# Eight-layer hybrid model on one core: the first attention's parts loaded in two halves and in another order among the maxima, two stores of parts later, the shared expert's weights ahead of the others

## The chip, the cores and the metric

The kernel is one program on one core of a Trainium2 chip: eight layers over 2,048 tokens of width 128 (four sequences of 512). The metric is the device time of one execution in microseconds (us). The kernel before took 1633.0 us as the median of three runs, from 1631.04 to 1635.89.

## The reference

Every layer adds its result to `x` (2,048 x 128). The change touches the first attention and the mixture of experts that runs as the second and the fourth layer; the other layers (a recurrent mixer, a second attention, retention, another mixture of experts twice) stay as they are.

```python
# layer 1: attention with a decay by distance, 16 heads of 8
q, k, v = split(x_normed @ w_attn)
logw   = -log1p(softplus(decay_raw) * log1p(distance))
att    = softmax(q @ k.T / sqrt(8) + causal + logw)
x      = x + (att @ v) @ w_proj
# layers 2 and 4: 7 routed experts with a capacity, and 1 shared expert (512 wide)
h      = layernorm(x_normed, g, b)
top2   = top_k(h @ Wr, 2)                       # two experts for a token
routed = scatter(gate * W2[e](silu(h @ W1[e]) * (h @ W3[e])))   # first 366 tokens of an expert
shared = (silu(h @ W1s) * (h @ W3s)) @ W2s
x      = x + routed + shared
```

## The kernel before, in words

The program is written out by hand for each engine: every layer is one or more blocks, in a block each engine runs its own list in order, and semaphores join them. At a block's end all engines meet. All ordinary transfers are issued by SP (SyncE) in the order of its list; POOL issues those with indices.

**Opening** (`mixed_model`, line 2666 on). SP loads `x` in four pieces and then the identity matrix `ident`, and waits for `ident` at once; POOL fills two tiles meanwhile. The next block, `norm_transpose`, normalises the pieces of `x` on DVE (each waits for its piece, `came[b]`) and transposes them on PE with `ident`, while SP loads weights and constants.

**First attention** (`decay_heads`). Query and key of each sequence are cut by DVE into three bf16 parts (`split3`, lines 276 to 279) that together hold the f32 value. SP stores the parts of a sequence to DRAM (`send_parts`, line 2142, four transfers) and loads them back in another layout (`load_parts`, lines 2060 and 2062), so that one product sums six cross terms: `qs` and `ks` hold 48 rows for each of two heads. The six terms are three runs (`RUNS`) of 3, 2 and 1 query parts against one key part; a load of a run has four transfers: `qs` and `ks`, each for two heads. The `ks` transfer of a run repeats one key part 3, 2 or 1 times by a broadcast. `qs` and `ks` have two slots, for even and odd sequences.

The work then goes by 32 pairs of heads, eight for a sequence, in steps -5 to 32. In step p, PE makes the scores of pair p + 5 (line 2215 is the first of them) of which DVE takes the maxima (lines 2449 to 2454); and it makes the scores of pair p + 1 once more, transposed (`crossed_scores`, line 2243), now less the maximum. For that the maxima of two pairs (a group g, 16 in all) are cut into parts by POOL, transposed by PE, copied by ACT (`rows`, line 2372), and sent by SP into three more rows of `qs` (`send_maxima`, line 2135, six transfers). ACT takes exponentials, DVE and POOL multiply by a table `weight`, and PE multiplies by the values (line 2282). The table is made by ACT (lines 2355 and 2359) from `softplus`, which DVE adds up at line 2440 after all four cuts; POOL then masks it (line 2389).

SP's order in this block is: store parts of sequences 0 and 1; wait until those of sequence 0 have landed; load sequence 0 (twelve transfers); store parts of 2 and 3; wait for all stores; then group by group the maxima, with one run of the next sequence behind each of the groups 0, 1 and 2 (sequence 1), 4, 5 and 6 (sequence 2), 8, 9 and 10 (sequence 3).

```python
for g in range(GROUPS):
    send_maxima(g)
    for nb in range(1, B):
        run = g - GPB * (nb - 1)
        if run == 0 and nb >= 2:
            sp.wait_ge(crossed.sem, crossed.at(6 * A_PAIRS * (nb - 1)))
        if 0 <= run < len(RUNS):
            load_parts(sp, S, nb, run, qs, ks, parts_q, parts_k)
```

**Experts** (`ffn0`, `capacity_block`; layers 2 and 4). Beside the normalisation SP loads the weights of all eight experts, `Wg`, `Wu` and `Wd`, 2 MB each. PE then waits for all three (`pe.wait_ge(loaded, loaded_at)`, ahead of the first product of line 616), runs three quarters of the shared expert, counts the tokens of each expert by two products (lines 639 and 640, after the second f of the first quarter), on which DVE's routing goes on, and then runs the seven experts and the last shared quarter.

Of the kernel before, what the change touches and what calls it, by code (L numbers as in the profile page):

```python
# [12 lines left out]
P = 128  # L13
# [89 lines left out]
def norm_transpose(nc, S, X, xnT, ident, twice=False, gain=None, shift=None, xn=None, logits=None, Wr=None, load=None, pad=None, came=None, here=None):  # L103

    scale, offset = (1.0 + EPS, EPS * EPS) if twice else (1.0, EPS)
    with ExitStack() as ctx:  # L106
# [17 lines left out]
        def _(dve):  # L124

            own = Steps(dve, S["dve"])
            for step in range(B + 1):
                b, done = step, step - 1
                if b < B:
                    if came is not None:  # L130
                        dve.wait_ge(came[b].sem, came[b].at(16))
# [356 lines left out]
def capacity_block(nc, S, X, xn, xnT, lp, Wg, Wu, Wd, gb, rows_in, outbox, ident, C, loaded, loaded_at, clear_outbox, outbox_zeroed):  # L488
# [17 lines left out]
    with ExitStack() as ctx:  # L506
# [84 lines left out]
        def _(pe):  # L591
# [1462 lines left out]
def load_parts(sp, S, b, run, qs, ks, parts_q, parts_k):  # L2054

    loaded = S["loaded0"], S["loaded1"]
    first, many = RUNS[run]
    for e in range(2):
        rows = slice(64 * e + first * A_HD, 64 * e + (first + many) * A_HD)
        sp.dma_start(qs[rows, b % 2, :, :].rearrange("p h t -> p (h t)"),  # L2060
                     parts_q[b, e, 0:many, :, :].rearrange("c d n -> (c d) n")).then_inc(loaded[b % 2].sem, 16)
        sp.dma_start(ks[rows, b % 2, :, :].rearrange("p h t -> p (h t)"),
                     parts_k[b, e, run, :, :].unsqueeze(0).broadcast_to([many, A_HD, A_PAIRS * T])).then_inc(loaded[b % 2].sem, 16)
# [8 lines left out]
def decay_heads(nc, S, xnT, w, drow, softplus, V, qs, ks, parts_q, parts_k, log_dist, keep, weight, Y, C, ident):  # L2072
# [4 lines left out]
    with ExitStack() as ctx:  # L2077
# [20 lines left out]
        loaded = S["loaded0"], S["loaded1"]  # L2098
# [27 lines left out]
        def _(sp):  # L2126
# [22 lines left out]
            for run in range(len(RUNS)):  # L2149
                load_parts(sp, S, 0, run, qs, ks, parts_q, parts_k)  # L2150
            send_parts(2)
            send_parts(3)

            for half in cut_stored:
                sp.wait_ge(half.sem, half.at(PER_STORE * (B // 2)))
            for g in range(GROUPS):
                send_maxima(g)
                for nb in range(1, B):
                    run = g - GPB * (nb - 1)
                    if run == 0 and nb >= 2:  # L2160

                        sp.wait_ge(crossed.sem, crossed.at(6 * A_PAIRS * (nb - 1)))
                    if 0 <= run < len(RUNS):
                        load_parts(sp, S, nb, run, qs, ks, parts_q, parts_k)

        @block.tensor
        def _(pe):
# [23 lines left out]
            def scores(p, u):  # L2191
# [3 lines left out]
                if u == 0:  # L2195
                    if p % A_PAIRS == 0:
# [229 lines left out]
        def _(dve):  # L2426
# [12 lines left out]
            dve.wait_ge(expd0.sem, expd0.at(3))  # L2439
            nc.vector.tensor_tensor(softplus[:, :], softplus[:, :], dt[:, :], ALU.add).then_inc(expd0.sem, 1)  # L2440
# [54 lines left out]
    for half in loaded:  # L2495
        half.passed(PER_LOAD * (B // 2))
# [376 lines left out]
```

## Time and profile before

| | |
|---|---|
| median of 3 runs | 1633.0 us (1631.04 to 1635.89) |
| profiled execution, its own time | 1627.83 us |
| span of its trace | 1626.0 us |
| busy PE, DVE, ACT, POOL | 86%, 61%, 39%, 25% of the span |
| mean granted TensorE clock | 0.908 |
| moved by DMA | 72.48 MB, mean 45 GB/s |

Times within the trace count from the first instruction. The timeline names an engine, a line of the kernel, and what an instruction writes and reads; a bracket is the time that the engine stood idle before it and what ended that. "SPq" rows are SP's issues of transfers: their length is the time of issuing, not of moving the data.

### The profile page before, as it was taken

The page shows a single profiled execution, that of the slowest core. Times are in us where ns is not written, and L with a number is a line of the kernel's source. Part 1 is how long each engine was busy: PE and PEld are TensorE (multiplying, and loading weights), DVE is VectorE, ACT ScalarE, POOL GpSimd, SP SyncE. Part 2 cuts the span into 40 slices and gives each one's busy share as a digit, 9 for nine tenths or more (in the row PEclk, how much of TensorE's full clock was granted, in tenths as well). Part 3 has the DMA queues.
Part 4 walks back from the last instruction along what each step waited for, and adds up shares of the span by engine and source line. Part 5 has one row for each costly group of instructions (what it writes and reads, how often), then busy time and mean ns, then how long its engine had stood idle before and what let it go on. Part 6 is the DMA issues. An engine that isn't in the chain of part 4 may idle for free. (4 is left out here: it accounts for less than half of the span.)

```text
span 1626.0 us, 21744 instructions
## 1 busy us (share of the span) xinstructions
PE 1395.3 (86%) x7738; PEld 784.8 (48%) x7738; DVE 996.2 (61%) x1942; ACT 639.7 (39%) x1366; POOL 409.7 (25%) x424
## 2 busy tenths in 40 slices
PE   4388989799679959895899999998999888979998
PEld 2123333566423345563466666668344345653443
DVE  5478876552458956235798999863344566544444
ACT  3544545332134334221576777651422203214221
POOL 1233334155210004541434343410400001114000
PEclk9589999699889979897899999997999988959999
DMA  4301100501233232103111111102000020020000
GB/s 107 82 22 41 33 10 2 233 14 34 79 92 110 58 142 92 34 28 110 34 27 29 32 27 27 30 13 68 1 1 0 7 68 1 1 68 0 7 6 13
DMA packets 42118, 72.48 MB, mean 45 GB/s; under 512 B 10717, under 2 KB 23614, under 8 KB 40470
## 3 DMA queue, kind: packets, MB, share of 16 engines
q1 hardware_dynamic: 39330, 65.96, 13.3%
q0 software_dynamic: 2688, 5.21, 1.1%
q8 instruction: 59, 0.97, 0.2%
q14 instruction: 41, 0.34, 0.1%
HBM read 48.57 MB, written 14.29 MB: 39 GB/s over the span
## 5 line engine op out<-in xcount | busy, mean ns | idle before, releaser
L1888 ACT ACTIVATE prob<-sc,nmax 128x512 f32<-128x512 f32 (+3 forms) x256 | 131.6, 526 | 12.4 <-DVE nmax L1937 11.9
L1949 DVE TENSOR_SCALAR prob<-prob,inv 128x512 f32<-128x512 f32 (+3 forms) x256 | 127.4, 550 | 3.4
L2337 ACT ACTIVATE pt<-st 128x512 f32<-128x512 f32 (+1 forms) x192 | 90.2, 522 | 99.0 <-PE st L2248 73.1
L465 DVE TENSOR_TENSOR su<-sg,pu 128x512 f32<-128x512 f32 x78 | 53.6, 687 | 115.5 <-ACT sg L404 115.5
L1937 DVE TENSOR_REDUCE nmax<-sc 128x2 f32<-128x1024 f32 (+3 forms) x128 | 102.4, 820 | 33.7 <-PE sc L1839 32.9
L1898 ACT ACTIVATE probT<-tp 128x1024 f32<-128x1024 f32 (+1 forms) x96 | 84.7, 882 | 86.3 <-PE tp L1849 86.3
L340 PE MATMUL po<-hid,Wd 128*128 128x512 f32 x208 | 110.5, 613 | 7.6 <-DVE hid L469 7.6
L329 PE MATMUL pa<-xnT,Wg 128*128 (+1 forms) x208 | 108.4, 603 | 4.8 <-ACT su L392 4.1
L404 ACT ACTIVATE sg<-pa 128x512 f32<-128x512 f32 x78 | 46.6, 597 | 164.2 <-PE pg L333 164.2
L330 PE MATMUL pu<-xnT,Wu 128*128 (+1 forms) x208 | 107.6, 599 | 0.0
L693 ACT ACTIVATE sg<-pa 128x366 f32<-128x366 f32 (+1 forms) x88 | 45.8, 520 | 141.3 <-PE pu L617 141.3
L1835 PE MATMUL sc<-kT,qT 64*128 64x128 f32 (+3 forms) x512 | 96.4, 474 | 4.6 <-POOL qT L1918 4.5
L204 PE MATMUL tp<-ident,xn 128*128 128x128 f32 x128 | 35.5, 433 | 73.3 <-DVE xn L119 73.3
L2413 POOL TENSOR_TENSOR pt<-pt,weight 128x256 f32<-128x256 f32 x64 | 66.7, 1044 | 122.4 <-ACT pt L2337 122.3
L1849 PE MATMUL tp<-ident,prob 128*128 128x128 f32 x640 | 87.9, 276 | 6.8 <-DVE prob L1949 6.0
L2282 PE MATMUL ob<-pt,V 128*32 128x128 f32 (+3 forms) x512 | 91.3, 458 | 1.3 <-ACT o L2379 1.2
L1862 PE MATMUL ob<-probT,V 128*64 128x128 f32 x1280 | 90.9, 280 | 0.0
L805 DVE TENSOR_TENSOR hid<-sg,pu 128x366 f32<-128x366 f32 (+1 forms) x64 | 35.5, 555 | 85.0 <-ACT sg L693 85.0
L1862 PEld LDWEIGHTS ob<-probT,V 128*64 128x64 f32 x1280 | 67.9, 136 | 33.0 <-ACT probT L1898 22.0
L119 POOL TENSOR_SCALAR xn<-X,mv,rs 128x128 f32<-128x128 f32 x32 | 26.0, 813 | 219.6 <-SPq L106 152.1
L632 PEld LDWEIGHTS po<-Wd,hid 128*128 128x128 f32 (+1 forms) x592 | 70.4, 192 | 12.3 <-DVE hid L805 5.0
L1849 PEld LDWEIGHTS tp<-ident,prob 128*128 128x128 f32 x640 | 68.5, 141 | 15.9 <-DVE prob L1949 15.5
(347 smaller groups left out, 2829.1 us busy)
## 6 DMA issues: line engine op xcount, KB each, us to landing
vb<-v_rows SPq DMA_DIRECT2D x32, 256.0 KB, 5.1
shifted<-plain SPq DMA_DIRECT2D x128, 64.0 KB
Wg<-in_ff_wg SPq DMA_DIRECT2D x2, 2048.0 KB
Wu<-in_ff_wu SPq DMA_DIRECT2D x2, 2048.0 KB
Wd<-in_ff_wd SPq DMA_DIRECT2D x2, 2048.0 KB
outbox<-zeros SPq DMA_DIRECT2D x8, 512.0 KB, 5.6
back<-outbox SPq DMA_DIRECT2D x8, 512.0 KB, 5.8
rows_in<-xn SPq DMA_DIRECT2D x8, 256.0 KB, 4.3
```

The lines of the kernel that those rows point to most:

```text
L329: nc.tensor.matmul(pa[:, f % 2, :], Wg[:, cols], xnT[:, tok], start=True, stop=True)
L330: return nc.tensor.matmul(pu[:, f % 2, :], Wu[:, cols], xnT[:, tok], start=True, stop=True)
L340: nc.tensor.matmul(po[:, :], Wd[:, f, :], hid[:, f % 2, :], start=(f == 0), stop=(f == FT - 1)).then_inc(down.sem, 1)
L1835: nc.tensor.matmul(sc[:, s % 2, e, at:at + w], qT[rows, n % 3, qi * P:(qi + 1) * P], kT[rows, b, 0:w], start=(i == 0), stop=False)
L1849: ins = nc.tensor.transpose(tp[:, e, c:c + P], prob[:, s % 3, e, c:c + P], ident[:, :])
L1862: ins = nc.tensor.matmul(ob[e * M_HD:(e + 1) * M_HD, qi * P:(qi + 1) * P], V[:, b * TPB + kj, :], probT[:, s % 2, e, at + kj * P:at + (kj ...
L1888: ins = nc.scalar.activation(prob[:, s % 3, e, at:at + w], sc[:, s % 2, e, at:at + w], ACT.Exp, bias=nmax[:, s % 3, e, i:i + 1], accum_out ...
L1898: nc.scalar.activation(probT[:, s % 2, :, 0:w], tp[:, :, 0:w], ACT.Copy).then_inc(copied.sem, 1)
L1937: ins = nc.vector.tensor_reduce(nmax[:, s % 3, :, i], sc[:, s % 2, :, at:at + w], AX.X, ALU.max, negate=True)
L1949: ins = nc.vector.tensor_scalar(p, p, inv[:, s % 3, e, i:i + 1], None, ALU.mult)
L2282: ins = nc.tensor.matmul(ob[row:row + 32, kj * P:T], V[:, b * TPB + kj, h + e:h + e + 2, :].rearrange("p h c -> p (h c)"), pt[:, p % 2, e, ...
L2337: nc.scalar.activation(pt[:, p % 2, e, u * T:u * T + w], st[:, n % 3, 0:w], ACT.Exp).then_inc(expd.sem, 1)
```

## The change

Five edits:

- The load of sequence 0 is made in two halves of four pairs each (24 transfers of half the size). The first half counts on a semaphore of its own, and the scores of pair 0 wait for that, those of pair 4 for the second.
- The parts of sequences 2 and 3 are stored behind the maxima of groups 2 and 3. The wait for all stores goes; each load waits for the stores of its own sequence.
- For the later sequences two runs are loaded behind the first of their groups (0, 4, 8) and the third run behind the second (1, 5, 9).
- `softplus` is added up after the third cut.
- `ident` is loaded right behind the first piece of `x`; nothing waits for it in the opening block, and the first statistics of DVE wait for both. In `ffn0` the shared expert's columns of `Wg`, `Wu`, `Wd` are loaded first, by three transfers of 256 KB, and counted apart; PE waits for these ahead of its first product, and for the rest ahead of the first routed expert.

```diff
-def load_parts(sp, S, b, run, qs, ks, parts_q, parts_k):
+def load_parts(sp, done, b, run, qs, ks, parts_q, parts_k, lo=0, hi=A_PAIRS):
...
-        sp.dma_start(ks[rows, b % 2, :, :].rearrange("p h t -> p (h t)"),
-                     parts_k[b, e, run, :, :].unsqueeze(0).broadcast_to([many, A_HD, A_PAIRS * T])).then_inc(loaded[b % 2].sem, 16)
+        sp.dma_start(ks[rows, b % 2, lo:hi, :].rearrange("p h t -> p (h t)"),
+                     parts_k[b, e, run, :, lo * T:hi * T].unsqueeze(0).broadcast_to([many, A_HD, (hi - lo) * T])).then_inc(done.sem, 16)
...
             sp.wait_ge(cut_stored[0].sem, cut_stored[0].at(PER_STORE))
-            for run in range(len(RUNS)):
-                load_parts(sp, S, 0, run, qs, ks, parts_q, parts_k)
-            send_parts(2)
-            send_parts(3)
-            for half in cut_stored:
-                sp.wait_ge(half.sem, half.at(PER_STORE * (B // 2)))
+            for done, lo in ((ahead_half, 0), (loaded[0], A_PAIRS // 2)):
+                for run in range(len(RUNS)):
+                    load_parts(sp, done, 0, run, qs, ks, parts_q, parts_k, lo, lo + A_PAIRS // 2)
             for g in range(GROUPS):
                 send_maxima(g)
-                for nb in range(1, B):
-                    run = g - GPB * (nb - 1)
-                    if run == 0 and nb >= 2:
+                if g in (2, 3):
+                    send_parts(g)
+                nb, step = g // GPB + 1, g % GPB
+                if nb < B and step < 2:
+                    if step == 0:
+                        sp.wait_ge(cut_stored[nb % 2].sem, cut_stored[nb % 2].at(PER_STORE * (nb // 2 + 1)))
+                    if step == 0 and nb >= 2:
                         sp.wait_ge(crossed.sem, crossed.at(6 * A_PAIRS * (nb - 1)))
-                    if 0 <= run < len(RUNS):
-                        load_parts(sp, S, nb, run, qs, ks, parts_q, parts_k)
+                    for run in ((0, 1), (2,))[step]:
+                        load_parts(sp, loaded[nb % 2], nb, run, qs, ks, parts_q, parts_k)
...
-            pe.wait_ge(loaded, loaded_at)
+            pe.wait_ge(*shared_here)
             for j, (kind, i) in enumerate(jobs):
                 if kind == "expert" and i == 0:
+                    pe.wait_ge(*all_here)
...
-            for dst, src in ((Wg, D["ff0_wg"]), (Wu, D["ff0_wu"])):
-                sp.dma_start(dst[:, :], src).then_inc(big.sem, 16)
-            sp.dma_start(Wd[:, :, :], D["ff0_wd"]).then_inc(big.sem, 16)
+            for done, cols in ((first, slice(E * FF0_DIM, F)), (big, slice(0, E * FF0_DIM))):
+                tiles = slice(cols.start // P, cols.stop // P)
+                for dst, src in ((Wg, D["ff0_wg"]), (Wu, D["ff0_wu"])):
+                    sp.dma_start(dst[:, cols], src[:, cols]).then_inc(done.sem, 16)
+                sp.dma_start(Wd[:, tiles, :], D["ff0_wd"][:, tiles, :]).then_inc(done.sem, 16)
...
-                    sp.dma_start(ident[:, :], D["ident"]).then_inc(start, 16)
-                    sp.wait_ge(start, 16)
+                        if b == 0:
+                            sp.dma_start(ident[:, :], D["ident"]).then_inc(came[b].sem, 16)
```

SP's list where the load of sequence 0 ends, before (after the name comes the size of the tile's side, rows x elements):

```order
L2062 DMA ks<-parts_k 16x1x4096
L2060 DMA qs<-parts_q 8x4096
L2062 DMA ks<-parts_k 8x4096
L2060 DMA qs<-parts_q 8x4096
L2062 DMA ks<-parts_k 8x4096
L2142 DMA parts_q<-cut_433 64x3x512
L2142 DMA parts_k<-cut_433 64x3x512
```

and now, where its first half ends:

```order
L2062 DMA ks<-parts_k 16x1x2048
L2060 DMA qs<-parts_q 8x2048
L2062 DMA ks<-parts_k 8x2048
L2060 DMA qs<-parts_q 8x2048
L2062 DMA ks<-parts_k 8x2048
L2060 DMA qs<-parts_q 24x2048
L2062 DMA ks<-parts_k 24x1x2048
```

Rows are half as long, the second half stands where the stores of parts 2 and 3 stood, and those have moved back by three groups of maxima.

SP's list from the maxima of groups 3 and 4 (twelve transfers) on, where sequence 2 is loaded, before:

```order
L2135 DMA qs<-rows 1x8x128 x12
L2060 DMA qs<-parts_q 24x4096
L2062 DMA ks<-parts_k 24x1x4096
L2060 DMA qs<-parts_q 24x4096
L2062 DMA ks<-parts_k 24x1x4096
L2135 DMA qs<-rows 1x8x128 x6
L2060 DMA qs<-parts_q 16x4096
L2062 DMA ks<-parts_k 16x1x4096
L2060 DMA qs<-parts_q 16x4096
L2062 DMA ks<-parts_k 16x1x4096
L2135 DMA qs<-rows 1x8x128 x6
L2060 DMA qs<-parts_q 8x4096
```

and now, from the maxima of group 4 on:

```order
L2135 DMA qs<-rows 1x8x128 x6
L2060 DMA qs<-parts_q 24x4096
L2062 DMA ks<-parts_k 24x1x4096
L2060 DMA qs<-parts_q 24x4096
L2062 DMA ks<-parts_k 24x1x4096
L2060 DMA qs<-parts_q 16x4096
L2062 DMA ks<-parts_k 16x1x4096
L2060 DMA qs<-parts_q 16x4096
L2062 DMA ks<-parts_k 16x1x4096
L2135 DMA qs<-rows 1x8x128 x6
L2060 DMA qs<-parts_q 8x4096
L2062 DMA ks<-parts_k 8x4096
```

The second run (16 rows) has moved from behind the maxima of group 5 to ahead of them, and the third (8 rows) from behind those of group 6 to behind those of group 5.

DVE's list at the end of the cuts, before:

```order
L279 TENSOR_TENSOR cut_433<-rest_432,cut_433 128x2x512
L276 CAST cut_433<-qk 128x2x512
L277 TENSOR_TENSOR rest_432<-qk,cut_433 128x1024
L278 CAST cut_433<-rest_432 128x2x512
L279 TENSOR_TENSOR cut_433<-rest_432,cut_433 128x2x512
L2440 TENSOR_TENSOR softplus<-softplus,dt 128x16
```

and now (lines from here on are counted in the changed kernel; tile numbers differ by one):

```order
L279 TENSOR_TENSOR cut_432<-rest_431,cut_432 128x2x512
L2446 TENSOR_TENSOR softplus<-softplus,dt 128x16
L276 CAST cut_432<-qk 128x2x512
L277 TENSOR_TENSOR rest_431<-qk,cut_432 128x1024
L278 CAST cut_432<-rest_431 128x2x512
L279 TENSOR_TENSOR cut_432<-rest_431,cut_432 128x2x512
```

The sum for `softplus` has moved ahead of the fourth cut and of that cut's wait for a store.

## Rows read from the trace of the kernel before

**Rows 1.** PE's waits, the whole span: total us, times, longest us.

```profile
PE sc L2215 <- DMA ks<-parts_k: 34.7, 4, 22.3
...
PE pa L616 <- DMA Wd<-in_ff_wd: 9.1, 2, 4.9
```

**Rows 2.** SP's waits in the first 30 us, same columns.

```profile
SPq L2669 <- DMA ident<-in_ident: 3.9, 1, 3.9
```

**Rows 3.** Timeline of the opening: start, length in us, instruction.

```profile
2.88 0.51 SPq L2674 DMA_DIRECT2D ident<-in_ident  x1
4.52 0.95 POOL L2693 MEMSET zeros<- 128x1024 f32 x1
...
8.30 0.87 DVE L133 BATCH_NORM_STATS2 stats<-X 128x6 f32<-128x128 f32 x4 [8.30 <-PEq L2669]
```

**Rows 4.** Timeline, from the load of sequence 0 to the first maxima sent.

```profile
35.25 0.89 SPq L2060 DMA_DIRECT2D qs<-parts_q  x1
...
36.91 1.23 DVE L279 TENSOR_TENSOR cut<-rest,cut 128x1024 bf16<-128x1024 f32 x1
...
43.28 9.90 ACT L2355 ACTIVATE weight<-log_dist,softplus 128x512 f32<-128x512 f32 x16 [6.08 <-DVE softplus L2440]
...
55.53 0.61 PE L2215 MATMUL sc<-ks,qs 48*128 48x512 bf16 x2 [22.26 <-DMA ks<-parts_k]
...
61.81 1.28 ACT L2360 ACT_TABLE_LOAD   x1
...
67.42 0.27 ACT L2372 ACTIVATE rows<-sc 48x128 bf16<-48x128 bf16 x1 [4.32 <-PE sc L2319]
```

**Rows 5.** Stretches: busy us of five engines, PE clock, DMA share of 16 engines, GB/s.

```profile
33.00:36.00 3.00, 0.28 (x3) 0.08 (x1) 1.77 (x2) 2.95 (x6) 0.00 (x0) 0.99 0.82 179
...
76.00:81.00 5.00, 1.72 (x10) 0.47 (x8) 3.08 (x3) 0.94 (x3) 3.83 (x4) 0.50 0.18 72
82.00:84.00 2.00, 1.13 (x5) 0.32 (x5) 1.65 (x3) 1.16 (x3) 0.00 (x0) 0.50 0.00 0
91.50:95.00 3.50, 3.50 (x30) 1.09 (x28) 3.50 (x5) 1.48 (x3) 1.39 (x5) 1.00 0.13 51
103.00:108.00 5.00, 1.12 (x6) 0.42 (x8) 0.15 (x1) 0.87 (x2) 0.63 (x3) 0.62 0.11 15
140.00:142.00 2.00, 2.00 (x20) 0.80 (x16) 2.00 (x4) 1.01 (x3) 0.73 (x1) 1.00 0.02 3
```

**Rows 6.** Timeline of DVE: the first maxima of steps 2, 8, 10 and 26.

```profile
97.20 1.23 DVE L2449 TENSOR_REDUCE nmax<-sc 128x2 f32<-128x1024 f32 x1 [0.70 <-PE sc L2217]
...
138.36 1.23 DVE L2449 TENSOR_REDUCE nmax<-sc 128x2 f32<-128x1024 f32 x1 [0.70 <-PE sc L2217]
...
150.04 1.23 DVE L2449 TENSOR_REDUCE nmax<-sc 128x2 f32<-128x1024 f32 x1 [0.70 <-PE sc L2217]
...
256.09 1.23 DVE L2449 TENSOR_REDUCE nmax<-sc 128x2 f32<-128x1024 f32 x1 [0.70 <-PE sc L2217]
```

**Rows 7.** Timeline of SP and PE round the maxima of groups 1 and 5.

```profile
90.33 0.39 PE L2243 MATMUL st<-qs,ks 51*128 51x512 bf16 x2
...
130.29 0.29 SPq L2060 DMA_DIRECT2D qs<-parts_q  x1
...
137.68 4.10 SPq L2135 DMA_DIRECT2D qs<-rows  x6
...
143.45 0.39 PE L2243 MATMUL st<-qs,ks 51*128 51x512 bf16 x2
```

**Rows 8.** The page's DMA queues: packets, MB, share of 16 engines.

```profile
q1 hardware_dynamic: 39330, 65.96, 13.3%
```

**Rows 9.** Timeline at the start of the first expert layer.

```profile
309.31 2.23 SPq L544 DMA_DIRECT2D rows_in<-xn  x4
...
313.87 0.29 DVE L743 CAST ob<-o 128x256 bf16<-128x256 f32 x1
313.90 2.07 PE L616 MATMUL pa<-xnT,Wg 128*128 128x512 f32 x2 [4.87 <-DMA Wd<-in_ff_wd]
```

More of the change, by code:

```diff
@@ L485, in routed_experts, with capacity_block @@
         s.passed(B)
-def capacity_block(nc, S, X, xn, xnT, lp, Wg, Wu, Wd, gb, rows_in, outbox, ident, C, loaded, loaded_at, clear_outbox, outbox_zeroed):
+def capacity_block(nc, S, X, xn, xnT, lp, Wg, Wu, Wd, gb, rows_in, outbox, ident, C, shared_here, all_here, clear_outbox, outbox_zeroed):
     E, FT, CAP = FF0_EXPERTS, FF0_DIM // P, FF0_CAPACITY
@@ L2059, in load_parts @@
         rows = slice(64 * e + first * A_HD, 64 * e + (first + many) * A_HD)
-        sp.dma_start(qs[rows, b % 2, :, :].rearrange("p h t -> p (h t)"),
-                     parts_q[b, e, 0:many, :, :].rearrange("c d n -> (c d) n")).then_inc(loaded[b % 2].sem, 16)
-        sp.dma_start(ks[rows, b % 2, :, :].rearrange("p h t -> p (h t)"),
-                     parts_k[b, e, run, :, :].unsqueeze(0).broadcast_to([many, A_HD, A_PAIRS * T])).then_inc(loaded[b % 2].sem, 16)
+        sp.dma_start(qs[rows, b % 2, lo:hi, :].rearrange("p h t -> p (h t)"),
+                     parts_q[b, e, 0:many, :, lo * T:hi * T].rearrange("c d n -> (c d) n")).then_inc(done.sem, 16)
+        sp.dma_start(ks[rows, b % 2, lo:hi, :].rearrange("p h t -> p (h t)"),
+                     parts_k[b, e, run, :, lo * T:hi * T].unsqueeze(0).broadcast_to([many, A_HD, (hi - lo) * T])).then_inc(done.sem, 16)
 def divide(own, nc, y, d):
@@ L2195, in scores @@
                 if u == 0:
-                    if p % A_PAIRS == 0:
+                    if p == 0:
+                        pe.wait_ge(ahead_half.sem, ahead_half.at(PER_LOAD))
+                    elif p == A_PAIRS // 2:
+                        pe.wait_ge(loaded[0].sem, loaded[0].at(PER_LOAD))
+                    elif p % A_PAIRS == 0:
                         pe.wait_ge(loaded[batch(p) % 2].sem, loaded[batch(p) % 2].at(PER_LOAD * (batch(p) // 2 + 1)))
@@ L2438, in _ @@
                 dve.wait_ge(parts_cut.sem, parts_cut.at(b + 1))
-            dve.wait_ge(expd0.sem, expd0.at(3))
-            nc.vector.tensor_tensor(softplus[:, :], softplus[:, :], dt[:, :], ALU.add).then_inc(expd0.sem, 1)
+                if b == 2:
+                    dve.wait_ge(expd0.sem, expd0.at(3))
+                    nc.vector.tensor_tensor(softplus[:, :], softplus[:, :], dt[:, :], ALU.add).then_inc(expd0.sem, 1)
             def largest(p, u):
@@ L2539, in attention_decay @@
             big.passed(9 * 16)
-            for c in came:
-                c.passed(16)
+            for b, c in enumerate(came):
+                c.passed(32 if b == 0 else 16)
             decay_heads(nc, S, xnT, w, drow, softplus, V, qs, ks, parts_q, parts_k, log_dist, keep, weight, Y, C, ident)
@@ L2553, in ffn0 @@
         xn, xnT = room.sb("xn", [P, NT, P]), room.sb("xnT", [P, B * T])
-        small, big = S["small"], S["big"]
+        small, big, first = S["small"], S["big"], S["made"]
         def load(sp):
@@ L2566, in ffn0 @@
         small.passed(32)
-        capacity_block(nc, S, X, xn, xnT, lp, Wg, Wu, Wd, gb, D["rows_in"][turn], D["outbox"][turn], ident, C, big.sem, big.at(48),
+        capacity_block(nc, S, X, xn, xnT, lp, Wg, Wu, Wd, gb, D["rows_in"][turn], D["outbox"][turn], ident, C, (first.sem, first.at(48)), (big.sem, big.at(48)),
                        lambda sp: clear(sp, turn), D["zeroed"][turn])
         big.passed(48)
+        first.passed(48)
 def ffn1(nc, S, X, C, D, ident, store=None):
@@ L2697, in load_constants @@
                 sp.dma_start(C[name][:, :], D[name]).then_inc(start, 16)
-            sp.wait_ge(start, 16 * (1 + len(C)))
+            sp.wait_ge(start, 16 * len(C))
         def store(sp, c):
@@ L2709, in _ @@
                     for b in range(B):
-                        sp.wait_ge(came[b].sem, came[b].at(16))
-            for c in came:
-                c.passed(16)
+                        sp.wait_ge(came[b].sem, came[b].at(32 if b == 0 else 16))
+            for b, c in enumerate(came):
+                c.passed(32 if b == 0 else 16)
         steps = {3: recurrent, 5: attention_mqa, 7: retention}
```

6 lines of the change are left out of this document (3 added, 3 removed).

## The prediction

> **What bounds the kernel now.** PE is busy 86% of the span, so I looked for the places where it stands still. The list of PE's waits has two entries that the change speaks of: the scores wait four times, 34.7 us in all, for transfers of `ks`, once for 22.3 us; and the expert layers wait twice, 9.1 us, for weights [rows 1]. The three shorter waits for `ks` come to 12.4 us, 4.1 each.
>
> The opening has no PE row. There SP's waits name `ident`, 3.9 us [rows 2], and the timeline shows that DVE's first instruction comes at 8.30, though POOL's last fill ended at 5.47 (4.52 + 0.95) [rows 3].
>
> The timeline of the attention shows two chains that run towards the first maxima sent: the load of sequence 0, issued from 35.25, for which PE starts at 55.53; and ACT's table, which starts at 43.28 when DVE has added up `softplus`, and ends at 63.09 (61.81 + 1.28). ACT copies the first maxima at 67.42, so the load is the later chain by some 4 us [rows 4].
>
> How the transfers run is read from the stretches. The stores of parts (rows of 1 KB) move 179 GB/s at a share of 0.82 of 16 engines, 13.6 GB/s an engine, so 1 KB in 75 ns. The load of a first run (rows of 8 KB) ends at 72 GB/s with a share of 0.18: some three engines work, 25 GB/s each, 8 KB in 0.33 us. The second run ends with 0.13: two engines [rows 5]. A broadcast of three copies is thus drawn by three engines, of two copies by two: a long tail in a near-empty queue.
>
> In the steady loop DVE's first maxima of two steps lie 11.68 us apart (138.36 to 150.04). From step 2 to step 26 there are 158.89 us where twelve times 11.68 are 140.16: the three waits for later sequences cost **18.7 us**, 6.2 each [rows 6]. 4.1 of that is the wait itself; the rest goes with the clock, granted at 0.62 from 103 to 108, around the first such wait, where it is 1.00 in the steady stretches [rows 5].
>
> **The change, part by part.**
>
> *Opening.* DVE now starts when POOL is done and the engines have met. From the end of SP's wait for `ident` (2.88 + 0.51 + 3.9 = 7.29) to DVE's start were 1.0 us; from 5.47 that gives 6.5, so 1.8 us are saved. `ident` goes three issues of 0.5 us earlier and lands near 5.8, inside this [rows 2, 3]. If it is the later one after all, 1.5. **-1.8.**
>
> *Load of sequence 0 in halves.* A row of 4 KB, on the line through 1 KB in 75 ns and 8 KB in 0.33 us, takes 183 ns, 0.56 of a whole row [rows 5]. The load took 20.3 us from issue to use [rows 4]. Scaled as a whole, the first half is there 8.9 us earlier; if a fixed 4.4 us (issue and landing of `ident`, 0.51 + 3.9 [rows 2, 3]) does not shrink, 7.0. I take 8.0. The bounds: 10.1, if half the bytes take half the time, and 0, if a row costs the same at any length. The second half needs 8.9 us more and is due with pair 4, some 16 us after pair 0 (three pairs take the 11.9 us from 55.53 to 67.42 [rows 4]). What is late next is ACT: `softplus` now follows the third cut, which ends at 38.14, so the table starts 4.9 us earlier and is done at 58.2; the first copy of maxima is due at 59.4. Without that edit ACT would be free at 63.1 and take back 3.7 of the 8.0. **-8.0.**
>
> *Stores of parts 2 and 3, moved back.* Four issues of at most 0.9 us behind groups 2 and 3. SP has 11.7 us for a group and needs 4.1 for its maxima [rows 6, 7]; 768 KB at 179 GB/s are 4.3 us. Both are through before the next group, and before the load that reads them (groups 4 and 8). Nothing. If that room were gone, the maxima behind them would be late.
>
> *Runs of later sequences earlier.* The last run now leaves one group, 11.7 us, earlier. The wait was 4.1, so the load is in time by 7 us and the whole 18.7 goes, with the clock's part. **-18.7.**
>
> *What these loads now delay.* All of SP's transfers leave by one queue [rows 8]. Eight transfers go ahead of the maxima of groups 1, 5 and 9 instead of four. For sequence 2 the loads start at 130.29 and the first run is through by 140 (share 0.02 after that). The second run adds 16 rows of `ks` and two of `qs` on its fullest engines: 18 x 0.32 = 5.8 us, to about 145.5. SP still issues group 5's maxima at 137.68, but PE needs them at 143.45 [rows 5, 7]: **2.0 us** of waiting. Sequence 3 runs at the same distances. For sequence 1 the first run is through by 82 (share 0.00), plus 5.8 is 87.8, and PE needs the maxima only at 90.33 [rows 5, 7]: nothing. That the tails of both runs fall on the same engines follows from the first load: apart, its fullest engine would carry 26 rows (16 of a broadcast, ten others), 8.6 us; 20.3 needs the 42 rows of both (13.9 us, and 4.4 fixed). That the maxima pass through those engines no row shows, so the bounds are 0 and, should the clock fall as at the old waits, 2.0 + 2.1 each. I take 2.0, since one queue carries both. **+4.0** for the two.
>
> The Trainium skill, "DMA: Bandwidth & Descriptors", section "Why a DMA increments its semaphore by 16 and not by 1", says that such a transfer uses the largest number of engines, up to 16, that divides the slowest dimension of both sides, and always the lowest-numbered ones. By that rule the maxima (eight pieces each) go over engines 0 to 7 and stand behind the broadcasts on 0 and 1; the shares of 0.18 and 0.13 agree with it, and no row shows an engine's number. With the rule the sum stands, and maxima on other engines would make it 4.0 less.
>
> *Experts.* PE entered the block near 309.35 (SP's first row is at 309.31) and stood until 313.90: 4.5 us saved; the second layer's wait is 9.1 - 4.9 = 4.2, less the same entry, 3.9 [rows 1, 9]. The shared weights are an eighth of the bytes and first in the queue. DVE's choice of experts is ready at 314.2, 4.8 us after PE's new start, and PE has two pieces of four products each, in pairs of up to 2.07 us, before it counts: PE stays the later one, so routing moves with it. The experts' own weights land when they did, and are used only after three quarters of the shared expert. **-4.5 and -3.9.**
>
> *Sum:* -1.8 - 8.0 - 18.7 + 4.0 - 8.4 = **-32.9 us**. Against the profiled execution, 1627.8, that is 1594.9. The median of the runs stands 5.2 us above that execution; from it, 1633.0 - 32.9 = **1600.1**.
>
> **The rivals.**
>
> 1. *Maxima pass freely* (their engines are not the loads'): 4.0 less, 1596. For it: PE waited little for them so far. Against: one queue.
> 2. *Half a load takes as long as a whole.* Then PE starts at 55.5 as before: 8.0 more, 1608. For it: a 1 KB row runs at half the bytes a second of an 8 KB row [rows 5]. Against: the tail behind the last issue was moving rows at 25 GB/s an engine, which is bytes. The Trainium skill, same page, section "Rules for kernel authors", speaks for this rival: it asks to join small transfers, and says that under 64 KB one pays mostly overhead; halves of the third run are 32 KB. No run shows such halves yet. The expert term failing instead (its 8.4) would give the same 1608.
> 3. *The loads choke the maxima: slower.* On the fullest engine 38 rows (16 + 16 of `ks`, 6 of `qs`) now stand ahead of the maxima, with 13.2 us from 130.29 to 143.45. At x us a row PE waits 38x - 13.2, plus 2.1 for the clock, twice. Against 36.9 saved elsewhere this decides from x = 0.78. At 1.0 it would be 2 x 26.9 = 53.8, so 1650. For it: the first load took 20.3 us for 42 rows, 0.48. Against: tails run at 0.33.
> 4. *The clock falls at both new waits:* 4.2 more, 1604.
>
> **How the numbers follow.** Forecast 0.60 (with the clock's case in it), rival 1 0.17, rival 2 in either form 0.20, rival 3 0.02, some loss of the same size unseen 0.01. The range takes in 1596 and 1608, and 3 to 4 us beyond for the medians' spread and the bounds of the first load: **1592 to 1611**. A measurement of this kernel can tell about 0.3%, 4.9 us; all cases but the third and the last lie 22 us or more below: faster 0.97, same 0.01, slower 0.02.
>
> **What would show it.** DVE's first instruction near 6.5. PE's first scores some 12 us after the first load's issue, where it was 20.3. No wait for `ks` after that; instead two waits of about 2 us for the maxima's rows, at the second and third sequence, and none at the first. The first product of the experts 0.1 us behind block entry. Wrong would be: PE waiting for ACT's copy in step -2, waits for maxima of 5 us and more, or DVE's choice after PE's count.

## The result, and the profile after

| | before | after |
|---|---|---|
| median of four runs each, beside each other | 1632.26 us | 1614.74 us |
| lowest to highest | 1631.04 to 1635.89 | 1613.35 to 1619.34 |
| profiled execution: span | 1626.0 us | 1612.4 us |
| profiled execution: own time | 1627.8 us | 1614.28 us |
| predicted | | 1600.1 us (1592 to 1611) |

The kernel became faster, by a ratio of 0.9894 (95% interval 0.9879 to 0.9909). That is 17.5 us between the medians, where 32.9 were predicted, and outside the range. The two profiled executions differ by 13.6 in their spans, since the one of before lay some 5 us under its median; what is read row against row below adds up to this 13.6.

The list of PE's waits of the changed kernel (total us, times, longest) answers to [rows 1]:

```profile
PE st L2248 <- DMA qs<-rows: 15.9, 4, 6.8
PE sc L2220 <- DMA ks<-parts_k: 14.8, 1, 14.8
PE tp L601 <- DMA xs<-rows_in,row_in: 13.4, 6, 2.8
...
PE lp L645 <- DVE slot_of L778: 2.5, 2, 1.3
...
PE pa L616 <- PEq L106: 0.6, 2, 0.3
```

Three of the four waits for `ks` are gone, and the one left fell from 22.3 to 14.8. The two waits for weights are 0.3 each; but PE now waits twice for DVE's routing in the expert layers (`slot_of`, 2.5 us, not in the list of before) and 13.4 us for the experts' rows, where it was 11.5. New in this length are the waits for the maxima's rows: 6.8 and 6.5 us, beside one of 2.2 at the start, which the kernel before had too (2.4), and one of 0.4.

The timeline of the opening (start, length, instruction; behind the bracket what released it) answers to [rows 2, 3]:

```profile
1.25 0.49 SPq L2685 DMA_DIRECT2D ident<-in_ident  x1
...
4.52 0.95 POOL L2703 MEMSET zeros<- 128x1024 f32 x1
8.30 0.87 DVE L133 BATCH_NORM_STATS2 stats<-X 128x6 f32<-128x128 f32 x4 [8.30 <-PEq L2679]
```

`ident` is issued 1.6 us earlier and SP waits for it no more, yet DVE starts at 8.30, to the hundredth as before.

The timeline of ACT and PE in the first load, against [rows 4]:

```profile
38.08 9.90 ACT L2360 ACTIVATE weight<-log_dist,softplus 128x512 f32<-128x512 f32 x16 [1.17 <-DVE softplus L2446]
...
46.60 0.61 PE L2220 MATMUL sc<-ks,qs 48*128 48x512 bf16 x2 [14.84 <-DMA ks<-parts_k]
...
58.56 0.27 ACT L2377 ACTIVATE rows<-sc 48x128 bf16<-48x128 bf16 x1 [0.65 <-PE sc L2324]
```

PE's first scores come 8.9 us earlier (55.53 to 46.60), and so do the first maxima (67.42 to 58.56). Some 0.3 of that was there before the load: its first transfer is issued at 34.94, where it was 35.25 [rows 4]. ACT waits for PE there, not PE for ACT.

Where that gain went is read off DVE's first maxima of a step. After, for steps 2, 8, 10, 12, 18, 20 and 26:

```profile
89.13 1.23 DVE L2455 TENSOR_REDUCE nmax<-sc 128x2 f32<-128x1024 f32 x1 [0.70 <-PE sc L2222]
...
124.17 1.23 DVE L2455 TENSOR_REDUCE nmax<-sc 128x2 f32<-128x1024 f32 x1 [0.70 <-PE sc L2222]
...
145.05 1.23 DVE L2455 TENSOR_REDUCE nmax<-sc 128x2 f32<-128x1024 f32 x1 [0.79 <-PE sc L2222]
...
156.95 1.23 DVE L2455 TENSOR_REDUCE nmax<-sc 128x2 f32<-128x1024 f32 x1 [0.70 <-PE sc L2222]
...
200.47 1.23 DVE L2455 TENSOR_REDUCE nmax<-sc 128x2 f32<-128x1024 f32 x1 [0.70 <-PE sc L2222]
...
212.24 1.23 DVE L2455 TENSOR_REDUCE nmax<-sc 128x2 f32<-128x1024 f32 x1 [0.70 <-PE sc L2222]
...
247.28 1.23 DVE L2455 TENSOR_REDUCE nmax<-sc 128x2 f32<-128x1024 f32 x1 [0.70 <-PE sc L2222]
```

The kernel before has steps 2, 8, 10 and 26 in [rows 6]; its steps 12, 18 and 20 are these:

```profile
168.41 1.23 DVE L2449 TENSOR_REDUCE nmax<-sc 128x2 f32<-128x1024 f32 x1 [0.79 <-PE sc L2217]
...
203.67 1.23 DVE L2449 TENSOR_REDUCE nmax<-sc 128x2 f32<-128x1024 f32 x1 [0.70 <-PE sc L2217]
...
220.96 1.23 DVE L2449 TENSOR_REDUCE nmax<-sc 128x2 f32<-128x1024 f32 x1 [0.70 <-PE sc L2217]
```

The lead of the changed kernel, row against row: 8.1 us at step 2; 14.2 at step 8, so the wait for sequence 1's `ks` gave 6.1; 5.0 at step 10, so 9.2 were lost at the first new wait; 11.5 at step 12 (6.5 won); 3.2 at step 18 (8.5 lost from the 11.7 of step 16); 8.7 at step 20 (5.5 won); 8.8 at step 26. The earlier runs won 18.1 us, and the waits that they made cost 17.7.

Behind the attention the same reading goes by PE's rows: the first transpose of the expert layer, its first product, and the first transpose of the layer behind it. After:

```profile
287.79 1.11 PE L204 MATMUL tp<-ident,xn 128*128 128x128 f32 x4 [4.17 <-DVE xn L119]
...
299.40 2.05 PE L616 MATMUL pa<-xnT,Wg 128*128 128x512 f32 x2 [0.33 <-PEq L106]
...
436.06 1.12 PE L204 MATMUL tp<-ident,xn 128*128 128x128 f32 x4 [13.11 <-DVE xn L119]
```

The kernel before has its first product in [rows 9]; its two transposes are these:

```profile
297.74 1.12 PE L204 MATMUL tp<-ident,xn 128*128 128x128 f32 x4 [4.17 <-DVE xn L119]
...
448.53 1.11 PE L204 MATMUL tp<-ident,xn 128*128 128x128 f32 x4 [13.04 <-DVE xn L119]
```

The lead is 10.0 us ahead of the experts, 14.5 at their first product, and 12.5 behind the layer: of the 4.5 us won at the entry, 2.5 are left. At the end of the program it is 13.6.

The timeline of SP and PE round the first of them, against [rows 7]:

```profile
116.17 0.30 SPq L2060 DMA_DIRECT2D qs<-parts_q  x1
...
120.16 0.62 SPq L2062 DMA_DIRECT2D ks<-parts_k  x1
123.49 4.09 SPq L2135 DMA_DIRECT2D qs<-rows  x6
127.62 0.47 SPq L2060 DMA_DIRECT2D qs<-parts_q  x1
...
136.09 0.61 PE L2248 MATMUL st<-qs,ks 51*128 51x512 bf16 x2 [6.77 <-DMA qs<-rows]
```

Eight loads, then group 5's maxima, then the third run's four. PE is there at 129.3, which is 13.1 us behind the first load, the distance that the prediction had; the maxima let it go 19.9 us behind it. In stretches (columns as in [rows 5]):

```profile
117.00:122.00 5.00, 5.00 (x42) 1.89 (x40) 4.62 (x8) 2.19 (x5) 2.56 (x6) 1.00 0.64 146
122.00:127.00 5.00, 4.95 (x37) 1.64 (x39) 4.30 (x6) 3.44 (x8) 1.45 (x2) 1.00 0.19 63
...
129.20:132.00 2.80, 0.13 (x2) 0.00 (x0) 0.55 (x2) 0.00 (x0) 1.31 (x5) 0.97 0.39 70
132.00:136.10 4.10, 0.01 (x2) 0.01 (x2) 0.00 (x0) 0.00 (x0) 0.00 (x0) 0.50 0.11 41
...
131.84:142.08 10.24, 5.99 (x26) 1.36 (x28) 3.14 (x3) 2.17 (x4) 0.72 (x1) 0.50 0.05 19
```

Some 146 GB/s at first, then a tail at shares of 0.1 to 0.2, two or three engines, with the rows of the third run in the middle of it (0.39). PE had stood still from 129.3; its clock is at half (1.2 GHz) for 10.2 us, beyond the wait's end. The packet records of the trace say what the tail held back. They give each row's start and length, and each arrival of a semaphore's increment, by which a transfer says that it has landed:

```
group 5, after: first load issued 116.17; rows of 8 KB from 117.08
  48 maxima rows of 256 B: 36 by 129, the last 12 from 133.98 to 134.29
  increments of their semaphore: the last 12 from 134.64 to 136.05; PE goes at 136.09
group 4, after, in a quiet queue: last row 116.65, last increment 117.00
```

A row of 8 KB took 0.33 us on average from 123 to 128.6, where two or three were moving at once, but 0.85 us from 121 to 123, where nine were, and 0.63 us from 128.7 to 132, while those of the third run moved.

### The profile page after: what moved, and what is told of

The parts are those of the page before. It is cut to its first block and busy times, and to the rows that moved or that the text cites. A ratio compares the mean times of both kernels' runs of the same rounds, so it can differ in the third digit from the quotient of the medians.

```text
span 1612.4 us, 21764 instructions
## 1 busy us (share of the span) xinstructions
PE 1392.6 (86%) x7738; PEld 781.1 (48%) x7738; DVE 1000.7 (62%) x1942; ACT 639.8 (40%) x1366; POOL 404.0 (25%) x424
## 3 DMA queue, kind: packets, MB, share of 16 engines
q1 hardware_dynamic: 40484, 65.96, 13.4%
## 5 line engine op out<-in xcount | busy, mean ns | idle before, releaser
L1889 ACT ACTIVATE prob<-sc,nmax 128x512 f32<-128x512 f32 (+3 forms) x256 | 131.5, 525 | 13.6 <-DVE nmax L1938 13.1
L1850 PEld LDWEIGHTS tp<-ident,prob 128*128 128x128 f32 x640 | 68.5, 141 | 15.6 <-DVE prob L1950 15.2
```

The lines of the kernel that those rows point to most:

```text
L1850: ins = nc.tensor.transpose(tp[:, e, c:c + P], prob[:, s % 3, e, c:c + P], ident[:, :])
L1889: ins = nc.scalar.activation(prob[:, s % 3, e, at:at + w], sc[:, s % 2, e, at:at + w], ACT.Exp, bias=nmax[:, s % 3, e, i:i + 1], accum_out ...
```

## The experiments

Where an experiment starts from "the change", its edit is shown against the changed kernel; ratios stand against runs of the kernel before on the same chip.

**The runs one group apart again.** Line 2157 and 2164:

```diff
-                if nb < B and step < 2:
+                if nb < B and step < 3:
-                    for run in ((0, 1), (2,))[step]:
+                    for run in (step,):
```

> The changed kernel (1614.7 us) with one run of a later sequence behind each of three groups of maxima again, the rest as changed. Theory 1, the broadcast tails of two runs on the same two engines hold up the maxima: both waits for the maxima (6.8 and 6.5 us) are gone, and the three waits for ks of about 4.1 us are back. The waits for maxima cost 9.4 + 8.6 us with the clock, the old ones 18.7, so about 1615 us, no change. Theory 2, the moved stores of parts hold them up: the waits for maxima stay beside the old ones, some 1633 us.

1615.02 us, ratio 0.9889 (0.9869 to 0.9909), where the changed kernel had 0.9894. PE's waits:

```profile
PE sc L2220 <- DMA ks<-parts_k: 31.0, 4, 15.5
...
PE st L2248 <- DMA qs<-rows: 2.6, 2, 2.2
```

The waits for `ks` are back (7.3, 4.1 and 4.1 beside the first load), those for maxima gone, and the time is the same. The regrouping of the runs, more than half of the predicted gain, brought nothing in sum.

**The second run behind the next group's maxima.**

```diff
-                    for run in ((0, 1), (2,))[step]:
+                    for run in ((0,), (1, 2))[step]:
```

> The changed kernel with the first run of a later sequence behind its first group and the second and third run behind the next group. Theory 1 (engines) and theory 3 (the bytes ahead of the maxima, on whatever engine): only one broadcast tail stands ahead of any maxima, as before the change, so no wait for maxima, and the last run still leaves a group earlier than before, so no wait for ks: about 18 us less, 1597 us. Theory 2 (stores): the waits stay, 1614 us.

1594.36 us, ratio 0.9758 (0.9738 to 0.9778). PE's waits, and a stretch from the clock's rise to the end of the attention:

```profile
PE sc L2220 <- DMA ks<-parts_k: 13.6, 1, 13.6
...
PE st L2248 <- DMA qs<-rows: 3.0, 3, 2.2
```

```profile
79.96:267.70 187.74, 181.25 (x1366) 67.80 (x1362) 156.49 (x224) 100.94 (x229) 75.19 (x118) 1.00 0.12 31
```

With 96 rows of 8 KB ahead of a group's maxima instead of 160, neither wait is left, and the clock stays full for 188 us. DVE's last maxima come at 229.60, 17.7 us before those of the changed kernel: what the two new waits had cost. The second and third run are issued right behind group 5's maxima here too, from 127.32 on, but the loads ahead of those had ended by 125.05: their last row moves at 127.98, and the last increment comes 0.34 us later.

**No broadcasts.** `load_parts` draws `ks` as one transfer of 8 rows for each copy:

```diff
-        sp.dma_start(ks[rows, ...], parts_k[b, e, run, ...].unsqueeze(0).broadcast_to([many, ...]))
+        for c in range(first, first + many):
+            sp.dma_start(ks[64 * e + c * A_HD:64 * e + (c + 1) * A_HD, ...], parts_k[b, e, run, ...])
```

> The changed kernel, its order kept, with each broadcast load of ks cut into 3, 2 or 1 plain transfers of eight rows. Same bytes ahead of the maxima, spread over eight engines instead of three and two: 16 rows on the fullest engine instead of 38. Theory 1 (few engines): maxima are there about 9 us after the loads begin, no wait, some 18 us less and about 1 us more from the first load, 1596 us. Theory 3 (bytes): the waits of 6.8 and 6.5 us stay, about 1614 us.

1610.19 us, ratio 0.9857 (0.9836 to 0.9877). The first scores come at 44.96, 1.6 us earlier, but the waits for maxima remain, 6.6 and 6.3:

```profile
119.50:128.00 8.50, 7.84 (x63) 2.95 (x59) 7.59 (x12) 4.12 (x10) 3.82 (x5) 1.00 0.54 71
```

The tail of two engines is now eight (0.54 of 16), and moves no more than before, 71 GB/s. All 48 maxima rows passed at 128 to 129.8, with the last increment at 133.95. That the broadcasts' few engines alone hold the maxima falls with this. The rows of the maxima did come sooner: the last one moves 15.5 us behind the first load's issue (114.22 to 129.71), where the changed kernel's takes 18.1. But the last increment came 4.2 us behind it, while the third run's rows moved. No run has both no broadcasts and the third run later, so what holds these increments is not shown.

**The third run one group later,** so that nothing follows groups 5 and 9 in the queue:

```diff
-                if nb < B and step < 2:
+                if nb < B and step < 3:
-                    for run in ((0, 1), (2,))[step]:
+                    for run in ((0, 1), (), (2,))[step]:
```

> The change, but the third run leaves one group later (behind the maxima of groups 2, 6 and 10), so that nothing stands behind the maxima of groups 5 and 9 in the queue; the eight transfers of the first two runs still stand ahead of them. Theory A (what counts is the rows ahead: 160 rows of 8 KB, which after the first 90 move at 8 to 9 a microsecond, whatever engines carry them): PE still waits 5 to 7 us for the maxima of groups 5 and 9, and in addition some 4 us for ks, as with the runs apart; the time is 1618 to 1626. Theory B (what counts is the third run behind them: without broadcasts the maxima's rows had moved by 129, yet their last increment came at 133.95, while the third run's rows moved): the waits for maxima fall to 2.5 us or less, those for ks of 4 us come back, and the time is 1610 to 1615.

1630.89 us in one run, above what either theory said. The waits for maxima are 4.2 and 4.1, between the two theories; three waits for `ks` came back, 7.3, 4.1 and 4.1, as with the runs apart. The first is the longer one, it seems, because parts 2 are stored ahead of that run: in both kernels SP issues these stores between the maxima of group 2 and the run. So the time tells nothing more.

```profile
126.05 0.30 SPq L2060 DMA_DIRECT2D qs<-parts_q  x1
...
143.37 0.61 PE L2248 MATMUL st<-qs,ks 51*128 51x512 bf16 x2 [4.15 <-DMA qs<-rows]
```

```profile
137.00:141.00 4.00, 2.21 (x20) 0.98 (x16) 2.62 (x6) 0.66 (x2) 2.47 (x6) 1.00 0.13 52
```

The last maxima row moved at 141.90 and the last increment came at 143.32. From the first load's issue that is 15.9 us to the row, where the prediction had 15.2 and the changed kernel has 18.1; and 1.4 us from the row to the increment, where the changed kernel has 1.8. That 1.4 is not for rows that follow, since the last row of 8 KB had ended at 141.80: six maxima rows had piled up on each of what seem two engines, and their increments come as two series of six, 0.17 us apart (142.26 to 143.10 and 142.45 to 143.32). By this one run, the 6.8 us are: **2.0** as predicted, **0.7** for rows a little slower, **2.6** for the third run behind (6.8 less 4.2, some 2.2 of it in the rows and the rest in the increments), and **1.4** between the last row and its increment: 6.7.

**The two halves of the partitions in turn** (no broadcasts, `ks` by copies, each for `e` 0 and 1):

```diff
-        for c in range(first, first + many):
-            sp.dma_start(ks[64 * e + c * A_HD: ...
+    for c in range(first, first + many):
+        for e in range(2):
+            sp.dma_start(ks[64 * e + c * A_HD: ...
```

> The kernel without broadcasts, its 8-row transfers of ks put in another order: each head's rows for partitions 0 to 63 and 64 to 127 in turn, where all heads of one half went before the other half. Same bytes, same number of transfers, same groups. Theory C (8 KB rows that are on their way to the same few neighbouring partitions share a narrow path, which is why eight of them at once took 0.9 us each where two at once took 0.31): more partitions are written at once, so a row takes 0.6 us or less, the waits for maxima fall from 6.6 and 6.3 to 4 us or less, and the first scores start 1.5 us or more before 44.96; about 1603. Theory A (a rate of the whole queue): nothing changes by more than 0.7 us, waits 6 to 7 us, 1609 to 1611.

1603.61 us in one run; the first scores 0.9 us earlier (44.06), the waits 5.7 and 4.1. The time is Theory C's, its mechanism is not: in the tail a row still takes 0.9 us, as the second stretch shows, and by DVE's rows 3.0 us are won up to the last maxima (244.12 to 241.07); the rest of the 6.6 arises behind the attention, in one execution.

```profile
115.20:119.00 3.80, 3.80 (x30) 1.24 (x30) 3.42 (x6) 2.17 (x4) 1.58 (x5) 1.00 0.86 173
119.50:128.00 8.50, 7.73 (x61) 2.89 (x59) 7.48 (x12) 4.12 (x10) 3.82 (x6) 1.00 0.51 69
```

**Rows of 4 KB:** the same, with later sequences loaded in two halves of the pairs as well.

```diff
-                        load_parts(sp, loaded[nb % 2], nb, run, qs, ks, parts_q, parts_k)
+                        for lo in (0, A_PAIRS // 2):
+                            load_parts(sp, loaded[nb % 2], nb, run, qs, ks, parts_q, parts_k, lo, lo + A_PAIRS // 2)
```

> The kernel of the halves in turn (no broadcasts), with the loads of the later sequences too in rows of 4 KB instead of 8 KB: two transfers for each one, the same bytes. Theory D: rows of 8 KB on eight engines at once run badly, 0.9 us each or 73 GB/s, and rows of 4 KB as in the first load, at 115 to 139 GB/s; the 160 rows' worth is through some 6 us sooner, and the waits for maxima fall from 5.7 and 4.1 to 2 us or less. Theory A (the queue gives these bytes some 73 GB/s behind the first 90 rows, whatever their length): 4 KB rows take 0.45 us each and the waits stay at 4 to 7 us. SP issues 28 transfers in 9.5 us, so its maxima leave some 2 us later; that alone delays nothing before 125.

1595.57 us in one run. The waits fell to 1.9 and 2.0, and these are SP's: with twice the issues, it sends group 5's maxima from 124.98 on, and their last row moves at 129.69.

```profile
124.98 4.01 SPq L2137 DMA_DIRECT2D qs<-rows  x6
...
130.09 0.39 PE L2251 MATMUL st<-qs,ks 51*128 51x512 bf16 x2 [1.87 <-DMA qs<-rows]
```

```profile
116.00:121.00 5.00, 5.00 (x40) 1.80 (x40) 4.60 (x8) 2.31 (x5) 2.44 (x6) 1.00 0.48 142
121.00:126.00 5.00, 4.96 (x39) 1.67 (x37) 4.30 (x5) 3.32 (x8) 1.56 (x2) 1.00 0.44 118
```

By 121 the first 90 rows' worth has started, but for 4 rows of 4 KB. Behind it, a smaller share of engines (0.44 against 0.51) moves 118 GB/s instead of 69, and the queue is empty of loads by 126. So here the 4 KB rows ran at 1.7 times the rate of the 8 KB rows. Whether it is the length, or what the columns of a half change where they are read from, stays open. So does a third cause: SP issues the loads until 124.9 here, and until 119.1 in the run above, so that fewer rows stand in the queue at once.

**The opening's increments on four engines.** Line 2676, and a fourth part for SP behind its issues:

```diff
-                for s in led[third::3]:
+                for s in led[third::4]:
...
+                    lead(sp, 3)
```

> The changed kernel with the opening's semaphore increments (one for each of about 130 semaphores, by PE, ACT and DVE, a third each) shared among PE, ACT, DVE and SP, a quarter each. DVE's first instruction came at 8.30 us with and without the wait for ident. Theory A, these increments set the end of the opening (about 43 an engine in about 7.5 us): DVE starts near 6.5 us and the time is about 1.8 us less. Theory B, POOL's fills or the loads of x set it: DVE still starts at 8.3 us.

1612.56 us in one run, its span 1610.4. The timeline:

```profile
6.56 0.34 SPq L2530 DMA_DIRECT2D w<-in_at_w  x1
...
6.61 0.87 DVE L133 BATCH_NORM_STATS2 stats<-X 128x6 f32<-128x128 f32 x4 [6.61 <-PEq L2679]
```

DVE starts 1.7 us earlier, nearly where the prediction had it, though nothing of `ident` was touched. What ended the opening, before and after, were the engines' rows of semaphore increments, PE's the last by the bracket.

**`softplus` back behind the fourth cut.**

```diff
-                if b == 2:
-                    dve.wait_ge(expd0.sem, expd0.at(3))
-                    nc.vector.tensor_tensor(softplus[:, :], softplus[:, :], dt[:, :], ALU.add).then_inc(expd0.sem, 1)
+            dve.wait_ge(expd0.sem, expd0.at(3))
+            nc.vector.tensor_tensor(softplus[:, :], softplus[:, :], dt[:, :], ALU.add).then_inc(expd0.sem, 1)
```

> The change, with the sum of softplus put back behind the fourth cut. As the prediction has it, ACT's table then starts near 43.3 and ends near 63.1, and ACT copies the first maxima some 4 us after 58.56; about 3.7 us are lost: 1618.4. Rival: DVE's fourth cut or another wait hides it: within 1.5 us of 1614.7.

1619.20 us, ratio 0.9909 (0.9892 to 0.9925): 4.5 us above the changed kernel's median, 2.4 by the ratios.

```profile
43.26 9.90 ACT L2360 ACTIVATE weight<-log_dist,softplus 128x512 f32<-128x512 f32 x16 [6.06 <-DVE softplus L2445]
...
63.10 0.27 ACT L2377 ACTIVATE rows<-sc 48x128 bf16<-48x128 bf16 x1
```

ACT copies the first maxima at 63.10, with no idle time ahead: the instant that the prediction had. That is 4.5 us behind the changed kernel, about half of what the halves won there. In this execution, the slowest of its four, PE then also waits 3.4 us for the maxima of group 1, which the changed kernel doesn't.

**PE waits for all expert weights,** one line more: `pe.wait_ge(*all_here)` behind `pe.wait_ge(*shared_here)` at line 649.

> The change, but PE waits for all weights again before the first expert layers' jobs; the order of the transfers stays. By the prediction's terms 8.4 us are lost: 1623. Rival, from the trace of the change (of the 4.5 us at the entry 2.6 are left at the second expert, and behind the attention's end only 3.7 us in all): 3 to 5 us are lost, 1618 to 1620, because DVE's choice, the transfer of rows and the clock take the rest in the changed kernel.

1624.03 us, ratio 0.9939 (0.9919 to 0.9959): 9.3 us above by the medians, 7.3 by the ratios, on both sides of the predicted 8.4. But the run doesn't measure that term: PE's two first products wait 6.8 and 6.2 us, more than the 4.9 and 4.2 of the kernel before. The first layer's weights land 20.7 us after their first issue here (286.35 to 307.08), where it was 18.9 (295.05 to 313.90).

```profile
307.08 1.19 PE L616 MATMUL pa<-xnT,Wg 128*128 128x512 f32 x1 [6.76 <-DMA Wd<-in_ff_wd]
```

```profile
PE pa L616 <- DMA Wd<-in_ff_wd: 13.0, 2, 6.8
```

So 12.4 us of waiting were put back (13.0 against 0.6), and some 7 to 9 of them show in the time.

**PE waits for both halves of the first load,** one line more: a wait for `loaded[0]` at pair 0.

> The change, but PE waits for both halves of sequence 0's load before pair 0. By the prediction's term 8 us are lost: first scores near 54, 1622.7. Rival (the first pairs would have waited for something else anyway, ACT's copies or the clock): first scores near 54, but the time of step -1 only some 5 us later, 1620 or less.

1619.29 us, ratio 0.9920 (0.9899 to 0.9940): 4.6 us above by the medians, 4.2 by the ratios.

```profile
54.08 0.61 PE L2221 MATMUL sc<-ks,qs 48*128 48x512 bf16 x2 [22.27 <-DMA ks<-parts_k]
...
254.70 1.23 DVE L2456 TENSOR_REDUCE nmax<-sc 128x2 f32<-128x1024 f32 x1 [0.70 <-PE sc L2223]
```

The first scores are 7.5 us later and the last maxima still 7.4 (254.70 against 247.28); the spans differ by 3.5 only. So the half load is worth 7.5 us as far as the attention goes, and some 4 of them are given back behind it. Of these, 2.1 go where the second attention starts: its first `kp` product comes at 746.54 against 740.68, its third `qp` product at 763.62 against 759.89. There the clock is at half from 722.35 to 746.24 in the changed kernel and from 729.27 to 749.75 in this one, and eight `kp` products take 6.43 and 5.26 us. Where such stretches fall differs from trace to trace; one execution of each doesn't settle what the rest is.

**Both finds together:** the second run behind the next maxima, and the increments on four engines; and the same without broadcasts, the halves in turn.

> Both finds together: the second run moved behind the next group's maxima, with the third (96 rows ahead of the maxima of a group instead of 160), and the opening's semaphore increments shared by four engines. If they don't touch each other: 1594.4 - 2.1 = 1592.3, no wait for ks, none over 1 us for maxima, DVE's first instruction near 6.6. If the clock gives a part of it back: up to 1594.5.

> The same, with ks loaded without broadcasts, the two halves of the partitions in turn. Theory A: the first load gains 1.6 us as it did alone, and nothing else changes: 1590.7. Theory C: 3 us or more, 1589 or less. If SP's 20 more issues for a sequence (0.34 us each, some 4 to 5 us a group) make its maxima late: waits of PE for maxima of over 1 us, and 1593 or more.

1594.84 us, ratio 0.9764 (0.9742 to 0.9786), and 1591.24, ratio 0.9769 (0.9738 to 0.9800), near the 1594.5 and the 1590.7 that were said. Both beat both kernels. With the first of these edits alone it was 0.9758: that the others add anything is not shown by the times. The spans overlap too: 1590.5 to 1594.7 with the first edit alone, 1588.3 to 1594.3 and 1587.2 to 1598.0 with the others. In the last kernel the clock is full from 76.4 us on through the attention:

```profile
76.40:264.00 187.60, 181.67 (x1368) 68.08 (x1366) 156.43 (x220) 100.96 (x230) 75.59 (x118) 1.00 0.16 32
```

## Why the prediction was wrong

*What these loads now delay (+4.0): the step that failed.* It measured +17.7, which is 13.7 us more. The mechanism was the one named, maxima behind the loads of one queue, at groups 5 and 9 and not at group 1; PE's need came at the predicted distance. Three things in its size were off. The 18 rows at 0.32 us were priced by a tail with nothing behind it, which was nearly right for that case (15.9 us where 15.2 were said, in the run with the third run later); but the third run stands right behind the maxima, and with it rows and increments were 2.6 us later; while its rows moved, rows of 8 KB took 0.63 us instead of 0.33. The step ended at the last row, though PE waits for the increment, 1.4 us later where six rows had piled up and 1.8 with the third run behind. And of its two bounds it left the clock out: 9.2 - 6.8 = 2.4 and 8.5 - 6.5 = 2.0 were lost with it, the 2.1 that stood in the text. The shares of the 6.8 us rest on one execution of each kernel; that the wait goes with the loads ahead, and the 17.7 with it, is shown by the run with the second run behind the next group. By rival 3's formula, 38x - 13.2 = 6.8, x was 0.53: about the 0.48 of the first load that was quoted for it, not the 0.33 that was quoted against.

By the Trainium skill, "DMA: Bandwidth & Descriptors", section "Why a DMA increments its semaphore by 16 and not by 1", each engine's increment lands only after that engine's data. The trace agrees as far as order goes: the last increment follows the last row by 0.35 us in the quiet queue and by 1.8 in the busy one. The page's rule on the number of engines, which the prediction cited, agrees with the shares too: two or three engines for broadcasts, 0.51 to 0.54 of 16 for transfers of eight rows. It was right and did not help: over eight engines the rows of the maxima came sooner, but no more bytes moved and the increments came as late.

*Opening (-1.8):* 0. The row that the prediction read named the cause in its bracket, PE's sequencer at line 2669 [rows 3]; it took the wait for `ident` that ended near it for the cause.

*Load in halves (-8.0):* 8.9 at the first scores, 8.1 at step 2, by the two traces; 7.5 by the experiment. Right, and so was the need for the edit of `softplus` (3.7 said; 2.4 to 4.5). In the whole time only some 4.4 of it showed, which the sum did not foresee.

*Later runs (-18.7):* 18.1. Right. *Stores of parts 2 and 3 (nothing):* no wait stands behind them in the changed kernel. *Experts (-4.5 and -3.9):* the waits for weights fell as said, to 0.3 each. But the time did not fall by as much: 2.5 of 4.5 were left behind the first layer, and in both layers together PE waited 2.5 us for routing and 1.9 more for the experts' rows, which is 4.4 of the 8.5 won. That "routing moves with it" held for the count and not for what follows. The lead grew by 3.6 us from the experts' entry to the end (10.0 to 13.6). The experiment's 7.3 to 9.3 is for 12.4 us of waiting.

With these in place of the predicted terms: 0 - 8.1 - 18.1 + 17.7 is -8.5 us, with 0.3 of lead from small differences -8.8 at the last maxima; 1.2 more up to the experts' entry and 3.6 behind it make the -13.6 of the two spans. The medians, which take in slower executions of the kernel before, differ by 17.5. Putting in the predicted 8.4 for the experts would give 16.9; that it comes near 17.5 is luck.

*Rivals:* 1 was wrong: the maxima were held up. 2 was wrong: the first half came 11.7 us after its first issue (34.94 to 46.60), the whole had taken 20.3. The Trainium skill, same page, section "Rules for kernel authors", holds that transfers should be joined and that under 64 KB one pays mostly overhead; here, behind the first 90 rows' worth, transfers cut from 64 KB to 32 KB moved 118 GB/s where whole ones moved 69, and the measurement decides. 4 had the clock right: 2.4 and 2.0, where it said 2.1 each. 3, the one that ends slower, came some halfway from the 0.33 of the tails to its point of 0.78.

## What to carry to other kernels

A small transfer that a busy queue carries comes late by more than the rows ahead of it: count what is issued right behind it while it still waits, count to the increment and not to the last row, and add what the clock gives up after the wait. Bytes moved ahead of need are only free if each gap between urgent transfers can hold them; here 96 rows of 8 KB fitted and 160 did not. Time won at one wait can come back at the next: of the waits for weights about half did. And read what released an instruction before taking the nearest wait that ends for its cause.

## What was not expected of the hardware

- Some eight DMA engines on rows of 8 KB ran at 69 to 71 GB/s (0.9 us a row, where a tail of two engines had 0.31), seven on rows of 4 KB at 118 GB/s (about 0.22 us a row). What makes the difference stays open.
- The last semaphore increment of a group's maxima came 0.35 us after its last row in a quiet queue, 1.4 us where six rows had piled up on an engine, 1.8 with loads right behind these, and 4.0 to 4.2 us in the two kernels without broadcasts that have the third run behind.
- A row of semaphore increments, shared by three engines, took the opening to 8.30 us; shared by four, to 6.61.
